# Transposing DMA in place of TensorE transposes of x1, from group 12 on, in a fused attention and mixture-of-experts block

**Profiler page.** The page is one execution under the profiler, slowest core; times in us unless marked ns, Lnnn a source line. Parts: engine busy times, 40 slices in busy tenths (PEclk is TensorE's granted clock), DMA queues, the critical chain, the costliest instruction groups (busy, mean ns, idle before and its releaser), DMA issues.

```text
span 428.2 us, 10938 instructions; the slowest of 8 cores (425.3 to 428.2 us)
## 1 busy us (share of the span) xinstructions
PE 398.4 (93%) x2729; PEld 262.5 (61%) x2729; DVE 386.0 (90%) x1499; ACT 339.3 (79%) x1074; POOL 359.7 (84%) x572
## 2 busy tenths in 40 slices
PE   5998798799999999999999999999999999989982
PEld 4676576667766666666666666666665655544420
DVE  4369779999999999999999999999989999888877
ACT  3366755578889898888888889888888877977983
POOL 6457634749999899999998999998889888989984
PEclk9999989999999999999999999999999999999998
DMA  5522201000011111111111011000000000010011
GB/s 166 92 65 66 58 15 48 25 2 28 26 49 52 49 51 52 51 50 51 51 51 43 10 51 51 26 26 27 25 28 27 26 26 27 25 52 25 26 50 49
DMA packets 11185, 18.40 MB, mean 43 GB/s; under 512 B 1267, under 2 KB 3059, under 8 KB 11124
## 3 DMA queue, kind: packets, MB, share of 16 engines
q1 hardware_dynamic: 10980, 17.51, 13.4%
q10 hardware_dynamic: 144, 0.20, 0.2%
HBM read 9.31 MB, written 8.39 MB: 41 GB/s over the span
## 4 chain that ended last, share of the span: by engine, by line
PE 68%; DVE 11%; ACT 7%; issue 7%; POOL 6%; DVEq 0%; ACTq 0%; POOLq 0%
PE pq L466 10%; PE px L512 10%; PE px L514 9%; PE px L513 9%; PE t L378 8%; PE t L429 5%; DVE acc L1054 4%; ACT prod L654 3%; PE t L384 3%; POOL xn L753 2%; DVE st L903 1%; PE pk L415 1%; PE px L466 1%; PE pq L401 1%; PE pq L403 1%
## 5 line engine op out<-in xcount | busy, mean ns | idle before, releaser
L654 ACT ACTIVATE prod<-px,gate 128x128 f32<-128x128 f32 x512 | 148.6, 395 | 13.8 <-PE px L514 12.7
L1054 DVE SCALAR_TENSOR_TENSOR acc<-px,gate,acc 128x128 f32<-128x128 f32 x312 | 107.2, 343 | 1.8
L512 PE MATMUL px<-we_h,x2h 128*128 128x512 f16 x256 | 96.9, 379 | 5.4 <-DVE acc L1054 3.0
L514 PE MATMUL px<-we_h,x2l 128*128 128x512 f16 x256 | 97.0, 379 | 0.0
L513 PE MATMUL px<-we_l,x2h 128*128 128x512 f16 x256 | 97.0, 379 | 0.0
L805 POOL TENSOR_TENSOR prod<-prod 128x1280 f32<-128x1280 f32 (+1 forms) x31 | 86.2, 2780 | 4.7 <-ACT prod L654 4.7
L753 POOL TENSOR_SCALAR xn<-xa,nmean,rs 128x128 f32<-128x128 f32 x128 | 55.4, 448 | 20.9 <-ACT rs L608 20.9
L770 POOL TENSOR_SCALAR xn<-x,nmean,rs 128x128 f32<-128x128 f32 x128 | 55.4, 447 | 0.2 <-ACT rs L608 0.2
L466 PE MATMUL pq<-mix,qt 128*128 128x256 f32 x224 | 54.3, 385 | 0.0
L813 POOL TENSOR_TENSOR prod<-prod 128x640 f32<-128x640 f32 (+1 forms) x31 | 46.0, 1483 | 0.1
L1054 DVE SCALAR_TENSOR_TENSOR acc<-px,gate,x 128x128 f32<-128x128 f32 x104 | 36.1, 347 | 10.5 <-PE px L514 9.9
(11 more groups left out here) (169 smaller groups left out, 971.5 us busy)
## 6 DMA issues: line engine op xcount, KB each, us to landing
xa<-in_x SPq DMA_DIRECT2D x32, 256.0 KB, 2.7
out<-acc SPq DMA_DIRECT2D x31, 256.0 KB, 2.0
prod<-in_L_ffn_expert_w SPq DMA_DIRECT2D x1, 512.0 KB
out<-acc SPq DMA_DIRECT2D x2, 128.0 KB, 1.7
wq<-in_L_conv_w_qkv ACTq DMA_DIRECT2D x1, 192.0 KB, 3.6
wo<-in_L_conv_w_out SPq DMA_DIRECT2D x1, 64.0 KB, 4.6
bo<-in_L_conv_b_out SPq DMA_DIRECT2D x1, 64.0 KB, 6.1
ln_s<-in_L_conv_ln_scale SPq DMA_DIRECT2D x1, 64.0 KB, 9.3
```

Of the source, the lines that this page charges most:

```text
L512: mm(bank, hi, we_h[:, w], start=True, stop=False)
L514: mm(bank, lo, we_h[:, w], start=False, stop=True).then_inc(S["exps" if half else "expv"], 1)
L654: last = af(prod[:, m % 2, e, tile_of(t)], unit_bank(m, 2 * t + 1)[:, e * P:(e + 1) * P], ACT.Copy, scale=gate[:, m % 2, t, HALF + e:HALF ...
L1054: v.scalar_tensor_tensor(out=a, in0=unit_bank(m, 2 * t)[:, e * P:(e + 1) * P], scalar=gate[:, m % 2, t, e:e + 1], in1=x2[:, m % X2, tile_o ...
```

**Starting point.**

| what | value |
|---|---|
| median of three runs | 429.11 us |
| the profiled execution's own time | 429.99 us |
| its span, slowest core (all cores 425.3 to 428.2) | 428.2 us |
| TensorE busy, of the span | 398.4 us, 93% |
| VectorE busy | 386.0 us, 90% |
| GpSimd busy | 359.7 us, 84% |
| ScalarE busy | 339.3 us, 79% |
| chain of waits, by engine | PE 68%, DVE 11%, ACT 7%, POOL 6% |

**Task.**

```python
# x: (32, 64, 64, 128) f32; _ln_c, _ln_t and the last lines of _L0_conv_ref normalise over the 128 channels
def _L0_conv_ref(x, w_qkv, w_out, b_out, ln_scale):      # linear attention, 4 heads of 32
    qkv = jnp.einsum('bhwc,cf->bhwf', x, w_qkv)
    q, k, v = jnp.split(qkv, 3, axis=-1)                 # each reshaped to (b, n, HEADS, DIM_HEAD)
    q = jax.nn.softmax(q, axis=-1) * (1.0 / np.sqrt(DIM_HEAD))
    k = jax.nn.softmax(k, axis=1)                        # over the 4096 tokens of an image
    v = v * (1.0 / n)
    context = jnp.einsum('bnhd,bnhe->bhde', k, v)
    out = jnp.einsum('bhde,bnhd->bnhe', context, q)
    out = jnp.einsum('bhwd,dc->bhwc', out, w_out) + b_out
    return layernorm(out) * ln_scale

def _L0_ffn_ref(x, router_w, router_b, expert_w, expert_b):   # 8 experts, the best 2 of each token
    router_probs = jax.nn.softmax(x @ router_w + router_b, axis=-1)
    top_p, top_i = jax.lax.top_k(router_probs, K)
    top_p = top_p / jnp.sum(top_p, axis=-1, keepdims=True)
    expert_out = jnp.einsum('bnd,edc->bnec', x, expert_w) + expert_b
    return weighted_sum_of_the_two(expert_out, top_p, top_i)

x = x + _L0_conv_ref(_ln_c(x), ...)
t = _to_tokens(x)
t = t + _L0_ffn_ref(_ln_t(t), ...)
```

**Modification.** For groups 0 to 11 nothing changes. For groups 12 to 31 TensorE no longer turns x1. ScalarE and VectorE split the rows of `xn1` in SBUF into `rows1` (high and remainder, f16), and the SyncE queue moves both halves with one transposing DMA into `x1s`, which now holds `x1h` and `x1l` side by side. The projections wait for that DMA.

```diff
+FIRST_BY_DMA = 12
-        x1h, x1l = sb("x1h", [P, XH, T * P], F16), sb("x1l", [P, XH, T * P], F16)
+        x1s = sb("x1s", [P, XH, 2, T * P], F16)
+        x1h, x1l = x1s[:, :, 0, :], x1s[:, :, 1, :]
+        rows1 = sb("rows1", [P, 2, 2, T * P], F16)
...
+        def wait_x1(eng, m):
+            if by_dma(m):
+                eng.wait_ge(x1_turned[m % 2], turns_before(m) + 16)
+            else:
+                eng.wait_ge(S["hi1"], m + 1)
+                eng.wait_ge(S["lo1"], m + 1)
...
             for n in range(4, SLOTS):
                 if n < M:
                     load(n)
+                m = n - LAG["lo1"]
+                if m < M and by_dma(m):
+                    sp.wait_ge(S["lo1"], m + 1)
+                    at_least(sp, S["q"], m - XH + 1)
+                    at_least(sp, S["kt"], m - XH + 1)
+                    sp.dma_start_transpose(x1s[:, m % XH, :, :].rearrange("p s (t c) -> p (s t) c", t=T),
+                                           rows1[:, m % 2, :, :].rearrange("p s c -> p (s c)")).then_inc(x1_turned[m % 2], 16)
                 m = n - LAG["store"]
...
             def turn_x1(m):
+                if by_dma(m):
+                    return
                 pe.wait_ge(S["xn1"], m + 1)
                 take("t0", (S["hi1"], m + 1), (S["lo1"], m + 1))
                 turn(t0, lambda t: xn1[:, m % XN, t, 0:P], S["x1t"])
...
             def split1(m):                                   # ScalarE
+                if by_dma(m):
+                    act.wait_ge(S["xn1"], m + 1)
+                    at_least(act, x1_turned[m % 2], turns_before(m))
+                    nc.scalar.copy(rows1[:, m % 2, 0, :].rearrange("p (t c) -> p t c", t=T), xn1[:, m % XN, :, 0:P]).then_inc(S["hi1"], 1)
+                    return
...
             def split1(m):                                   # VectorE
                 dve.wait_ge(S["hi1"], m + 1)
+                if by_dma(m):
+                    v.tensor_tensor(rows1[:, m % 2, 1, :].rearrange("p (t c) -> p t c", t=T), xn1[:, m % XN, :, 0:P],
+                                    rows1[:, m % 2, 0, :].rearrange("p (t c) -> p t c", t=T), ALU.subtract).then_inc(S["lo1"], 1)
+                    return
                 v.tensor_tensor(x1l[:, m % XH, :], t0[:, :], x1h[:, m % XH, :], ALU.subtract).then_inc(S["lo1"], 1)
```

More of the change, by code:

```diff
@@ L266, in metaformer_kernel @@
         y_out = [sem(f"s_y_out{r}") for r in range(4)]
+        x1_turned = [sem(f"s_x1_turned{r}") for r in range(2)]
         block = ctx.enter_context(nc.Block())
@@ L279, in half_of, with by_dma, turns_before @@
             return slice(h * (T // 2) * P, (h + 1) * (T // 2) * P)
+        def by_dma(m):
+            return m >= FIRST_BY_DMA
+        def turns_before(m):
+            return 16 * sum(g % 2 == m % 2 for g in range(FIRST_BY_DMA, m))
+        def wait_x1(eng, m):
[4 more added lines that the diff above has]
+                eng.wait_ge(S["lo1"], m + 1)
         def stats_done(signal, n):
@@ L392, in project_q @@
             def project_q(m):
-                pe.wait_ge(S["hi1"], m + 1)
-                pe.wait_ge(S["lo1"], m + 1)
+                wait_x1(pe, m)
                 if m == 0:
@@ L749, in normalise_x1 @@
                 pool.wait_ge(S["nmean"], n + 1)
-                at_least(pool, S["x1t"], m - XN + 1)
+                at_least(pool, S["x1t"], min(m - XN + 1, FIRST_BY_DMA))
                 at_least(pool, S["ctx"], m - XN + 1)
```

**Estimate beforehand.** TensorE, VectorE and GpSimd were taken to bound the slots almost equally. Waiting of 2.1 us in 17 slots made 36 us, cut to 32 by drift, giving 461 us, 8 times in 10 between 440 and 477.

**Outcome.** The edit cost 9.9% of the run time.

The kernel takes 473.7 us, the median of four runs (469.36 to 476.5), where the kernel before takes 429.88 us (428.85 to 430.75) beside it. The ratio is 1.0987, with a 95% interval of 1.0904 to 1.1069: about 10% slower. Ratios and intervals here leave out a run in the slower state (of these four the one of 476.5 us), while the medians take in all. The profiled execution took 469.36 us, with a span of 467.5 us on its slowest core; before it was 428.2 us, so the span grew by 39.3 us.

What follows compares the result with a forecast made beforehand.

Steps and rivals of the forecast that it cites:

- VectorE waits for GpSimd: VectorE's subtraction, both inputs in SBUF, stands until the running GpSimd instruction ends; seen as 1.75 us against 0.68 us.
- The wait per slot: Main slots: subtraction starts at 204.10 inside the pair sum ending at 206.42, so 2.3 us of waiting, 17 slots.
- 0.18 us of slack: VectorE fills 11.32 of each 11.50 us slot; the remaining 0.18 us was taken off the wait, leaving 2.1 us.
- the forecast's own rows: Trace before: subtraction beside a GpSimd sum took 1.75 us, ending about 0.55 us after it; 0.68 us with GpSimd idle.
- Some drift of the phase should save part: Subtraction and pair sum in the 17 slots would shift somewhat against each other, cutting the loss from 36 to 32 us.
- the other outcome: Subtraction slips between two GpSimd instructions, VectorE's 0.18 us per slot comes out, 426 us; chance of over 0.5% faster 0.10.
- 8.8 us of TensorE work: Four TensorE transposes per group removed, 0.44 us each group over 20 groups; VectorE then limits, so some 3 us could come out.
- the transposing DMA needs no room: DMA has over a slot before the k projection reads it; plain transfers land in 2.0 to 2.7 us, no wait expected.

**Why the prediction was right in direction and near in size.**

The main cause of the loss is that VectorE's subtraction, which makes the f16 remainder of x1, stands until GpSimd's pair sum (`sum_pairs`, one addition of 2.9 us) is over, once both its inputs lie in SBUF: 36.3 us of the 39.3 us by which the span grew. With nothing but one input of that subtraction moved back to PSUM the kernel took 430.35 us (before 429.02); with nothing but the input moved to SBUF in the kernel before, it took 467.36 us. The prediction named this cause and forecast 461 us, in a range of 440 to 477; measured were 473.7 us.

- That VectorE waits for GpSimd was read from one instruction near the end of the trace before, 1.75 us beside GpSimd and 0.68 us alone. It held. The Trainium skill, page "SBUF — State Buffer", section "SBUF: two separate sides", describes a port pair of the two engines that is locked for the whole instruction. For a single pair sum the trace agrees: 2.88 us, ending 0.57 us after the sum. With the sum cut into five back-to-back instructions the wait ran to the end of the fifth in 15 of 17 slots (3.31 to 3.62 us), longer than the one instruction of the Trainium skill; here the measurement decides. In the other two slots it ended with the piece that was running (0.73 and 0.75 us), and why is open.
- The wait per slot was forecast at 2.3 us, less 0.18 us of slack, in 17 slots: 36 us. Measured were 17 subtractions of over 2 us, with 2.1 us of waiting each (47.9 us in all, less 17 times 0.68): 36 us. That the two agree is partly luck. The 2.3 us run from the start of the subtraction to the end of the pair sum; by the forecast's own rows (an end 0.55 us after GpSimd's, 0.68 us without a wait) the wait is 2.2 us, and the slack that was taken off was not there.
- "Some drift of the phase should save part" is the step that failed, with 4 us. Nothing drifted. In all 17 slots the subtraction started 0.42 to 1.24 us after the start of the pair sum, as before (0.38 to 1.23). GpSimd waits in every slot for a result of VectorE (L1059; 25.2 us in 13 waits between 150 and 330 us), so a VectorE that is 2.2 us late makes the next pair sum as late.
- The slack of 0.18 us, from which 3 us of gain was worked out for the other outcome, was not there. It is a wait of VectorE, once a slot, for an expert matmul of TensorE. With the conflict taken away and TensorE's transposes gone it stayed at 0.18 us, TensorE in turn waited 0.2 us of the slot for VectorE, the slot stayed at 11.50 us and the kernel at 430.35 us. The 8.8 us of TensorE work that the change removes are worth nothing on the path.
- That the transposing DMA needs no room was right: it lands in 3.1 us, and the kernel with all 20 of them and no conflict took what the kernel before took (ratio 1.0011, interval 0.9994 to 1.0028).
- Not foreseen was the clock. TensorE now has gaps of 2.4 us in every slot. In two slots of the profiled core its granted clock fell behind such a gap, to 0.89 of its full 2.4 GHz as a mean over the slot (a part of it at the lower level, 1.2 GHz), and these were 1.5 us longer each. Why these two and not the others is open.

Of the 12.7 us between 461 and 473.7, some 4 are the drift that did not come and 3 the clock. Another 4 us lie between the profiled execution (469.36 us) and the median; the clocks of the cores differ in all four runs (0.965 to 0.993), and how much of this they explain was not settled.

**What to carry to other kernels.**

Before a VectorE operation with two tensor inputs is moved from PSUM to SBUF, look at what GpSimd runs at that moment: the wait hides in the duration of the VectorE instruction, not in its idle time, so compare the duration of the same form in a stretch where GpSimd is idle. Where three engines share the limit, as here, work taken off one of them bought nothing, and a wait put on another cost in full in every slot. An idle 0.18 us on a nearly full engine was no slack either: it was a wait for another of the three. Cutting the long GpSimd instruction into five back-to-back pieces made things worse (489.75 us). With GpSimd standing still between the pieces the kernel took 449.81 us, and GpSimd, with its longer sum, was then the fullest engine (12.48 of 12.93 us of a slot).

**What the runs showed of the hardware that was not expected.**

- Five GpSimd additions of 0.73 us back to back: a VectorE subtraction of 0.68 us that came during the first was over only after the last (3.44 us at the median). One that came 0.53 us into the second was let in behind it (0.75 us). The same five, each behind a semaphore wait, let it in after the first (0.72 us).
- With the waits between pieces, the subtraction met GpSimd's normalisation instead in the later slots, four back-to-back instructions with one tensor input each. In 14 of 16 slots it came during the third and was let in before the fourth: it took 0.68 us, and the fourth 0.94 to 0.97 us, not 0.45. As additions with two inputs also let it in at one boundary, the number of inputs alone does not decide.
- A transposing DMA of 256 KB between SBUF rows took 1.24 us on the SyncE queue and landed after 3.1 us; the 20 of them added 21,120 packets, all under 512 bytes, and with the conflict taken away they cost no time that could be measured (430.35 us with them, 429.02 before).
